# One VectorE subtraction in the attention phase of a two-layer transformer block, moved one step earlier

### What is the reference?

```python
q = (x @ Wq).reshape(B, S, H, hd)              # H = 16 heads, hd = 32
kv_latent = x @ Wkv
k = (kv_latent @ Wk).reshape(B, S, H, hd)
v = (kv_latent @ Wv).reshape(B, S, H, hd)
mask = (ki <= qi) & ((qi - ki < WINDOW) | (ki < PERSIST))   # 128 and 16
scores = jnp.einsum('bqhd,bkhd->bhqk', q, k) * scale
scores = jnp.where(mask[None, None], scores, jnp.finfo(scores.dtype).min)
attn = jax.nn.softmax(scores, axis=-1)
out = jnp.einsum('bhqk,bkhd->bqhd', attn, v).reshape(B, S, D)
return out @ Wo
...
x = x + s * g        # s: the attention, g: silu of the experts' output
```

### What was edited?

On DVE the offset of `out_lo` goes from X_AT + 8 to X_AT + 7. X_AT is 17 and a tile has 16 steps, so with h the step within the next tile, `divide` stays at h = 7, `out_lo` goes from h = 9 to h = 8, and `out_hi` on ACT stays at h = 8. In the order of DVE it was: `top` (h = 8), `top` (h = 9), `copy_out` (h = 9), `out_lo`, `top` (h = 10). It becomes: `top` (h = 8), `out_lo`, `top` (h = 9), `copy_out` (h = 9), `top` (h = 10). The first `project` stays at h = 12 on PE. Nothing else differs.

```diff
                 if (u := tile_of(s, X_AT + 6)) is not None:
                     divide(u)
-                if (u := tile_of(s, X_AT + 8)) is not None:
+                if (u := tile_of(s, X_AT + 7)) is not None:
                     out_lo(u)
                 if (u := tile_of(s, X_AT + 15)) is not None:
                     finish(u)
```

### What does the profiler show before the change?

One profiled execution on the slowest core, in us unless ns is written; L12 is line 12 of the kernel. 1 busy time (PEld: TensorE's weight loads), 2 busy tenths in 40 slices (PEclk: granted clock), 3 DMA queues, 4 the chain that ended last, 5 costly groups with the idle time before them and its releaser, 6 DMA issues. The chain is left out here.

```text
span 4461.6 us, 69429 instructions
## 1 busy us (share of the span) xinstructions
PE 4154.0 (93%) x23045; PEld 3556.0 (80%) x23046; DVE 2114.4 (47%) x4125; ACT 1661.8 (37%) x3234; POOL 1351.8 (30%) x2020
## 2 busy tenths in 40 slices
PE   6975999799999999999988999997899999999998
PEld 5864777689989999989976777775688888788887
DVE  4447888744444444444436445543343333333333
ACT  2214787643334444434423333331232222222222
POOL 0002454455555555555540333334000000000000
PEclk9877999999999999999999999997899999999999
DMA  5767787455555655655645434431432321221321
GB/s 194 280 236 188 139 165 138 104 136 116 119 124 128 129 125 125 133 116 129 144 66 209 137 123 150 145 101 53 151 104 69 104 97 64 100 97 64 102 81 45
DMA packets 351912, 561.41 MB, mean 126 GB/s; under 512 B 33089, under 2 KB 198625, under 8 KB 347490
## 3 DMA queue, kind: packets, MB, share of 16 engines
q1 hardware_dynamic: 282770, 394.19, 29.6%
q0 software_dynamic: 68944, 164.62, 17.4%
HBM read 384.36 MB, written 174.34 MB: 125 GB/s over the span
## 5 line engine op out<-in xcount | busy, mean ns | idle before, releaser
L1250 POOL DMA_INDIRECT acc_d<-e_yw,e_to x208 | 335.9, 1615 | 286.8 <-ACT e_yw L1407 270.3
L2312 POOL DMA_DIRECT2D out<-d_res x32 | 17.3, 542 | 1306.1 <-DVE d_res L2544 1306.1
L2491 DVE TENSOR_TENSOR d_h<-d_sg,d_psU 128x512 f32<-128x512 f32 x144 | 99.1, 688 | 520.1 <-PE d_psU L107 461.8
L983 ACT ACTIVATE a_pr<-a_sm,a_nmax 128x272 f32<-128x272 f32 x512 | 263.8, 516 | 125.1 <-DVE a_nmax L1037 120.9
L105 PE MATMUL e_psG<-e_gu,e_xT 128*128 128x352 f32 x832 | 289.1, 347 | 9.7 <-DVE e_xT L1461 9.4
L1469 DVE TENSOR_TENSOR e_h<-e_sg,e_psU 128x352 f32<-128x352 f32 x208 | 108.3, 521 | 390.9 <-ACT e_sg L1420 388.4
L107 PE MATMUL e_psG<-e_gu,e_xT 128*128 128x352 f32 x832 | 271.0, 326 | 0.0
L106 PE MATMUL e_psG<-e_gu,e_xT 128*128 128x352 f32 x832 | 270.9, 326 | 0.0
L105 PE MATMUL e_psU<-e_gu,e_xT 128*128 128x352 f32 x832 | 270.1, 325 | 0.0
L106 PE MATMUL e_psU<-e_gu,e_xT 128*128 128x352 f32 x832 | 268.8, 323 | 0.0
L105 PE MATMUL e_psY<-e_wd,e_hT 128*128 128x512 f32 (+1 forms) x624 | 265.6, 426 | 1.2 <-DVE e_hT L1452 1.2
(11 more groups left out here) (430 smaller groups left out, 12031.0 us busy)
## 6 DMA issues: line engine op xcount, KB each, us to landing
d_gu_raw<-in_wgu SPq DMA_DIRECT2D x144, 512.0 KB, 3.3
qk_d<-f_qk SPq DMA_DIRECT2D x32, 1024.0 KB, 6.5
a_q<-qk_d SPq DMA_DIRECT2D x96, 256.0 KB
a_k<-qk_d SPq DMA_DIRECT2D x96, 256.0 KB, 4.7
e_rawgu<-in_w_gate SPq DMA_DIRECT2D x32, 704.0 KB, 6.1
e_rawgu<-in_w_up SPq DMA_DIRECT2D x32, 704.0 KB, 5.9
b_gu_raw<-in_wgu SPq DMA_DIRECT2D x40, 512.0 KB, 3.9
xT_d<-f_xT SPq DMA_DIRECT2D x16, 1024.0 KB, 13.5
```

The source lines that it names most:

```text
L983: act.activation(pr[half][:, h % HH, :], sm[s % SR][:, :], ACT.Exp, bias=nmax[s % SR][:, :], scale=-1.0, accum_out=rs[u % 2][:, h:h + 1]). ...
L1250: pool.indirect_dma_start(env.acc_d, bass.IndirectOffsetOnAxis(ap=to[:, :].bitcast(U32), axis=0), yw[:, :], None, compute_op=ALU.add).then ...
L2491: ins = dve.tensor_tensor(hv[q % 2][:, :], sg[q % 2][:, :], psU[:, :], ALU.mult)
```

### How fast was the old version?

| what | value |
|---|---|
| median of 3 runs | 4457.94 us (4455.57 to 4463.38) |
| the profiled execution: its time / its span | 4463.38 us / 4461.6 us |
| PE busy | 4154.0 us, 93% |
| DVE busy | 2114.4 us, 47% |
| ACT busy | 1661.8 us, 37% |
| POOL busy | 1351.8 us, 30% |
| granted TensorE clock, mean | 0.958 |
| `out_lo` (line 1064), 32 times | 678 to 691 ns each, first at 409.3 us, last at 873.1 us |

### Faster or slower?

The kernel now needs 0.86% more time.

| | before | after |
|---|---|---|
| median | 4458.31 us of 4 runs (4455.57 to 4463.38) | 4496.55 us of 4 runs (4491.15 to 4503.83) |
| profiled execution: time / span | 4463.38 / 4461.6 us | 4502.13 / 4500.4 us |
| ratio, after to before | | 1.0086, 95% interval 1.0069 to 1.0101 |

The change makes the kernel slower, by 38 us or 0.86%. 4479 us was forecast, with a range up to 4488.

The account below looks back on a forecast made before the run. No engine was taken to bound the attention phase throughout, but VectorE around the moved operation. A 0.75 us delay, a little absorbed, counted 0.65 us for each of 32 tiles: +21 us, 4479 us, range 4462 to 4488.

Parts of the forecast that it names:

- The direction: Whole kernel: slower, chance 0.83; within 0.2%, 0.12; faster, 0.05.
- the mechanism of the stall: Attention phase: in-order DVE stands still before the moved subtraction until ScalarE's copy ends, about 0.7 us.
- A wait of about 0.7 us on VectorE: After the mask operation over at 650.12 us, DVE idles until about 650.8 us for ScalarE's copy.
- 0.75 us late: The mask operation of 651.61 us starts at about 652.4, 0.75 us later; exponential and transposes follow by about the same.
- the 0.19 us that the transposes waited for the exponential: Before the transposes at 652.75 us, PE was said to wait 0.19 us for the exponential at 652.08.
- a little would be absorbed: Where PE has spare time, a little of the 0.75 us delay is absorbed, leaving 0.65 us for each tile.
- the sum of the time: Attention phase: 0.65 us for each tile, times 32, gives +21 us and 4479 us.
- The way to a faster kernel that the prediction named: Score buffers carry the stall; output projection starts earlier, low part 0.2 us sooner: 6 us less, 4452 us; faster, chance 0.05.

### Why was the prediction wrong?

The main cause is a stall of VectorE. Moved one step earlier, the subtraction stands right behind one mask operation, at a moment when ScalarE has not yet finished the high part that it subtracts. VectorE works in order and stands idle for 0.63 us in each whole tile of 128 queries, and 22 us of the loss come of that. It is followed by a second loss, which the wait brings about by way of TensorE: kept waiting, it drops to half its clock in some tiles, another 19 us.

- The direction, and the mechanism of the stall, were right. A wait of about 0.7 us on VectorE was forecast, and the trace shows 0.63 us. With the subtraction in its new place but no ScalarE result to wait for (it subtracted a slice of the weights and so left out the true low part), the kernel took 4454.45 us (ratio to before 0.9991, interval 0.9977 to 1.0004); with the old order and only the wait added it took 4501.28 us (1.0089, interval 1.0062 to 1.0116). So it is the wait, not the order.
- The stall was expected to reach the mask operation, the exponential and the transposes behind it, 0.75 us late. It did, 0.72 us late at each of the three. No engine is the bound of the whole tile, but the limit passes from one to the next, and this stretch was VectorE's: before the change it worked there without a gap.
- The forecast took the 0.19 us that the transposes waited for the exponential as a wait of TensorE. That row is its weight load; the matmuls' own row, at 652.75 us of the trace before, shows no idle time. Nothing in the sum hangs on it.
- It was expected that a little would be absorbed where TensorE has spare time, 0.65 us left for each tile and 21 us in all. Nothing was absorbed: a tile at full clock went from 15.1 to 15.8 us, which is about 0.71 us for each of the 31 intervals between the 32 divisions, 22 us. It is more than the idle time of 0.63 us because an operation that has nothing to wait for starts a little before the end of the one ahead: in the kernel without the wait the subtraction began 0.35 us behind the start of a mask operation of 0.43 us, in the changed kernel 1.07 us behind it. The size of this term was nearly right, the absorption was not.
- The step that failed is the sum of the time: the stall was its only term, and TensorE's granted clock, 1.00 in the rows before, was left where it was, without a word on it. In the changed kernel the clock fell from 2.4 to 1.2 GHz in 12 of 30 tiles, for some 3.4 us each time, just where the first projection matmuls begin, and such a tile takes 17.3 us instead of 15.8. With one more fall in the last, shorter interval, that is 13 times about 1.5 us, 19 us. The changed kernel with four unused matmuls for each tile laid into TensorE's idle time kept the stall of 0.63 us and the 15.8 us tile, had no fall of the clock in any tile, and took 4477.14 us (1.0042, interval 1.0025 to 1.0058), which agrees with the predicted 4479 us for the stall alone: its loss of 18 us has an interval of 11 to 26 us. From the first division to the last the traces took 464.26 us before, 505.17 us after and 486.22 us with those matmuls, so the stall gives 22 us and the clock 19 us; the rest of the program gives back 2 us, and the spans differ by 38.8 us.
- The way to a faster kernel that the prediction named, a projection that starts earlier because its low part is ready earlier, did not open. The subtraction did start 0.25 us sooner behind the division (1.67 against 1.92 us), but the first projection matmul came 0.6 us later, for in TensorE's order it stands behind a wait for an exponential, which had itself become late.

A sign of the second loss was in the trace before. In the stretch that the stall lengthens, TensorE was already idle for 1.04 of 3.0 us, in gaps of 0.42 and 0.62 us, while it was almost gapless in the rest of the tile (11.11 us busy in the 11.49 us that follow). The change made that 1.29 of 3.6 us, a longer stretch with nearly the same share of idle time (35 and 36%); that this would be enough could not be read from it. The Trainium skill, "TensorE: Matmul & The Clock Gate", section "Part 1: The HAM clock gate", gives the two levels of the clock, 1.2 and 2.4 GHz, and in the section "A second HAM failure mode: psum-queue depth-cycling" of that page it says that short idles between groups of matmuls can make the clock go back and forth. The trace of the kernel after agrees: the longest idle of TensorE inside a whole tile is 0.63 us, and the clock fell. The kernel before has idle times as long in each tile and no fall in any of the 30. Why the clock falls after the change and not before, and in 12 tiles and not in all, is left open; tiles with the same busy time (2.31 of 3.6 us) kept or lost the clock.

### What carries over to other kernels?

Before an operation is moved earlier on an in-order engine, look up when its last operand is ready and what stands behind it in the queue: work without a wait that stood ahead of it now stands behind it, and where that engine worked without gaps, each tile can pay the whole wait, as here. Where TensorE is near its bound and has a stretch with several short gaps, a delay that lengthens the stretch can cost about as much again through the clock (here 19 us beside 22), so price it with the rows of the clock and not only with the wait. A bare wait added to the unchanged order, and the moved operation with its wait taken away, separate order from waiting in two runs.

### What did the hardware show that was not expected?

In 12 of 30 whole tiles the granted clock fell to 0.50 with no idle of TensorE longer than 0.63 us ahead of it, in a tile where PE is busy 14.1 of 15.8 us when the clock holds. Each fall lasted about 3.4 us and cost 1.5 us of the tile. Four matmuls of 128x512 for each tile, whose results nobody reads, made the changed kernel faster than without them: 4477.14 us (1.0042 of before) against 4496.55 us (1.0086 of before).
